# Causal attention's row maxima: the triangular mask moved from VectorE's reduction to bfloat16 matmuls on TensorE, and a bank ring reordered

## The diff under test

Before, VectorE read a diagonal tile with an instruction that adds a triangular table of -3e38 and takes the maximum. Now TensorE adds the mask in PSUM: behind the tile's score matmuls come, for each head, one bfloat16 matmul over 128 columns and one over 64 columns, each contracting 64 rows of constant matrices whose product is -80,000 where a key comes later than the query and 0 elsewhere. VectorE then takes a plain maximum of every tile. The constants come in one load of 128x7x128 floats and are cast to bfloat16 at the stage's start. In the ring, the sum z of the last iteration's second half now comes before the projection of q's second half, and VectorE's cast of that half is put behind the next t tile's reads, as the cast of k's second half already was.

```diff
-LOWEST = -3e38
+MASK_ROW, MASK_COL = 250.0, -320.0
...
-        ([EARLY[0]], [EARLY[1]], [EARLY[2]], [("q", 1), ("z", 1)]),
+        ([EARLY[0]], [EARLY[1]], [EARLY[2]], [("z", 1), ("q", 1)]),
...
-        later = sb("ca_later", [P, BT])
-        raw = sb("ca_raw", [P, P])
-        rows = sb("ca_rows", [P, P], BF16)
+        msk = sb("ca_msk", [P, 7, P])
+        mk = sb("ca_mk", [P, 7, P], BF16)
...
-                sp.dma_start(raw[:, :], a["c_max_rows"]).then_inc(s_c, 16)
-                sp.dma_start(later[:, :], a["c_later"]).then_inc(s_c, 16)
+                sp.dma_start(msk[:, :, :], a["c_masks"]).then_inc(s_c, 16)
...
-                        width = min(BT, (t + 1) * P - c * BT)
+                        width, diagonal = min(BT, (t + 1) * P - c * BT), c == t // TPB
                         for h, r in enumerate(HEADS):
-                            pe.matmul(PS[:, bank[h], 0:width], qb[r, t * P:(t + 1) * P], kb[r, c * BT:c * BT + width],
-                                      start=True, stop=True).then_inc(s_ring, 1)
+                            mm = pe.matmul(PS[:, bank[h], 0:width], qb[r, t * P:(t + 1) * P], kb[r, c * BT:c * BT + width],
+                                           start=True, stop=not diagonal)
+                            if not diagonal:
+                                mm.then_inc(s_ring, 1)
+                        if diagonal:
+                            for h, r in enumerate(HEADS):
+                                pe.matmul(PS[:, bank[h], width - P:width], mk[r, A0, :], mk[r, MX0, :], start=False, stop=False)
+                            for h, r in enumerate(HEADS):
+                                pe.matmul(PS[:, bank[h], width - HD:width], mk[r, A1, :], mk[r, MX1, HD:P],
+                                          start=False, stop=True).then_inc(s_ring, 1)
...
-                        mm = pe.matmul(PS[:, bank[h], off:BT], rows[r, :], MR[r, u, queries], start=False, stop=True)
+                        mm = pe.matmul(PS[:, bank[h], off:BT], mk[r, ON, :], MR[r, u, queries], start=False, stop=True)
...
-                            tile, to = PS[:, 5 + (num + h) % 3, 0:width], mh[:, h * KT + t, c:c + 1]
-                            if c == t // TPB:
-
-                                ins = dve.tensor_tensor_reduce(tile, tile, later[:, BT - width:BT], 1.0, LOWEST,
-                                                               ALU.add, ALU.max, to)
-                            else:
-                                ins = dve.tensor_reduce(to, tile, AX.X, ALU.max)
-                            ins.then_inc(s_bank[(num + h) % 3], 1)
+                            dve.tensor_reduce(mh[:, h * KT + t, c:c + 1], PS[:, 5 + (num + h) % 3, 0:width], AX.X,
+                                              ALU.max).then_inc(s_bank[(num + h) % 3], 1)
...
-                        dve.tensor_copy(rows[:, :], raw[:, :]).then_inc(s_set, 1)
+                        dve.tensor_copy(mk[:, :, :], msk[:, :, :]).then_inc(s_set, 1)
...
-                                if of[1] == ("k", 1):
+                                if of[1] in (("q", 1), ("k", 1)):
                                     late = of
```

More of the change, by code:

```diff
@@ L2119, in causal @@
         HEADS = [slice(HD * h, HD * (h + 1)) for h in range(2)]
+        A0, A1, SC0, SC1, MX0, MX1, ON = range(7)
         SETS = 2
@@ L2170, in _ @@
                     sp.wait_ge(s_mr[u], 16 * 2 * PARTS * ITERS // 2)
-                sp.wait_ge(s_c, 64)
+                sp.wait_ge(s_c, 48)
                 sp.wait_ge(s_w0, 16)
@@ L2257, in between @@
                     if k == 0:
-                        pe.wait_ge(s_c, 64)
+                        pe.wait_ge(s_c, 48)
                         pe.transpose(PS[:, 4, D:D + 3 * NP], braw[:, :], IDN[0:3 * NP, 0:3 * NP]).then_inc(s_bt, 1)
@@ L2451, in between @@
                     if k == 0:
-                        dve.memset(mh[:, :, :], LOWEST).then_inc(s_set, 1)
-                        dve.wait_ge(s_c, 64)
-                        dve.tensor_copy(rows[:, :], raw[:, :]).then_inc(s_set, 1)
+                        dve.memset(mh[:, :, :], -3e38).then_inc(s_set, 1)
+                        dve.wait_ge(s_c, 48)
+                        dve.tensor_copy(mk[:, :, :], msk[:, :, :]).then_inc(s_set, 1)
                         dve.wait_ge(s_bt, 1)
@@ L2511, in constants @@
         "c_blocks": np.kron(np.eye(2, dtype=np.float32), np.ones((HD, HD), np.float32)),
-        "c_max_rows": np.tile(np.repeat(np.arange(HD)[:, None] < PARTS, P, axis=1), (2, 1)).astype(np.float32),
-        "c_later": np.where(np.arange(BT)[None, :] - (BT - P) > np.arange(P)[:, None], LOWEST, 0.0).astype(np.float32),
+        "c_masks": masks(),
         "c_route": np.concatenate([E1 - np.arange(E1), P * np.arange(SEQ // P), np.arange(MAXT)]).astype(np.float32),
```

## The computation

```python
def _L1_attn_ref(x, W_qkv, b_qkv, W_out, b_out):
    qkv = x @ W_qkv + b_qkv
    ...
    scores = jnp.einsum('bqhi,bkhi->bhqk', Q, K) / jnp.sqrt(jnp.float32(HEAD_SIZE))
    mask = jnp.triu(jnp.full((S, S), -10000.0, dtype=scores.dtype), k=1)
    scores = scores + mask
    probs = jax.nn.softmax(scores, axis=-1)
    vals = jnp.einsum('bkhi,bhqk->bqhi', V, probs)
    vals = vals.reshape(B, S, NUM_HEADS * HEAD_SIZE)
    return vals @ W_out + b_out

x = L0_attn_x
x = x + 0.5 * _L0_ffn_ref(_layernorm(x, axis=-1), ...)
x = x + _L0_attn_ref(_layernorm(x, axis=-1), ...)
x = x + 0.5 * _L0_ffn_ref(_layernorm(x, axis=-1), ...)
x = x + 0.5 * _L1_ffn_ref(_layernorm(x, axis=-1), ...)
x = x + _L1_attn_ref(_layernorm(x, axis=-1), L1_attn_W_qkv, L1_attn_b_qkv, L1_attn_W_out, L1_attn_b_out)
x = x + 0.5 * _L1_ffn_ref(_layernorm(x, axis=-1), ...)
```

## The kernel as it stood

| what | value |
|---|---|
| time, median of 3 (lowest to highest) | 4312.76 us (4311.56 to 4314.61) |
| the profiled execution: its own time / its span | 4312.76 us / 4310.6 us |
| busy over the span: TensorE, VectorE, ScalarE, GpSimd | 3664.0, 3126.4, 2000.5, 1187.6 us |
| first and last start of a tile with a mask on VectorE (L2411) | 2909.2 us, 3933.1 us |
| z fill of two successive iterations (L2209) | 3410.79 us, 3443.01 us |
| L2411, VectorE add, mask and maximum, 512 wide, x1 | 0.69 us, then its accumulator read 0.13 us |
| L2414, VectorE maximum alone, 512 wide | mean 683 ns; two in a row 1.29 us |
| L2411, 128 wide | mean 313 ns, then the accumulator read, mean 140 ns |
| L2200, weight load of a t tile, 64x128 bfloat16 | 93 ns |
| L2397, cast of k on VectorE, 128x512 | mean 414 ns |

### Profiler output for the unedited kernel

One profiled execution on the slowest core, in us unless ns is written; L12 is line 12 of the kernel. 1 busy time (PEld: TensorE's weight loads), 2 busy tenths in 40 slices (PEclk: granted clock), 3 DMA queues, 4 the chain that ended last, 5 costly groups with the idle time before them and its releaser, 6 DMA issues. The chain is left out here.

```text
span 4310.6 us, 59958 instructions
## 1 busy us (share of the span) xinstructions
PE 3664.0 (85%) x20847; PEld 1626.9 (38%) x20847; DVE 3126.4 (73%) x7330; ACT 2000.5 (46%) x2982; POOL 1187.6 (28%) x1186
## 2 busy tenths in 40 slices
PE   6999999889789789999997874548999999998464
PEld 2222222254344422222224444544444444443464
DVE  7999999366666799999974664356767767765434
ACT  2677777521344337777773112323444444443132
POOL 1000000010312100000000114434666666666533
PEclk8999999999899879999998986778999999999587
DMA  4111111200300041111112012330000000000233
GB/s 119 56 54 52 49 52 50 91 25 1 105 1 1 24 106 49 52 52 54 53 38 100 1 46 73 87 90 2 2 2 2 2 2 2 2 2 17 83 100 93
DMA packets 326956, 192.82 MB, mean 45 GB/s; under 512 B 168606, under 2 KB 282066, under 8 KB 326658
## 3 DMA queue, kind: packets, MB, share of 16 engines
q1 hardware_dynamic: 310594, 155.14, 13.4%
q0 software_dynamic: 14336, 33.58, 2.7%
q10 hardware_dynamic: 1728, 0.28, 0.0%
HBM read 119.74 MB, written 67.90 MB: 44 GB/s over the span
## 5 line engine op out<-in xcount | busy, mean ns | idle before, releaser
L774 DVE TENSOR_REDUCE ra_mh<-PS 128x1 f32<-128x512 f32 x2048 | 1300.1, 683 | 21.3 <-PE PS L640 9.6
L722 ACT ACTIVATE ra_p<-PS 128x1024 f32<-128x1024 f32 x1024 | 994.2, 1021 | 436.4 <-PE PS L648 436.0
L657 PE MATMUL PS<-ra_p,ra_va 128*32 128x512 f32 x4096 | 563.8, 605 | 0.3
L648 PE MATMUL PS<-ra_q,ra_k 75*128 75x512 bf16 x2048 | 537.2, 383 | 3.8 <-ACT ra_p L722 1.5
L610 POOL DMA_DIRECT2D o_heads<-rp_rot x128 | 67.4, 531 | 1482.7 <-ACT rp_rot L730 1482.7
L2336 ACT ACTIVATE ca_p<-PS 128x1024 f32<-128x1024 f32 (+3 forms) x384 | 304.8, 811 | 357.9 <-PE PS L2235 355.9
L2386 POOL TENSOR_TENSOR ca_s<-ca_s,ca_p 128x1024 f32<-128x1024 f32 (+3 forms) x256 | 412.3, 1611 | 75.4 <-ACT ca_p L2336 54.8
L640 PE MATMUL PS<-ra_ko,ra_qo 48*128 48x512 bf16 x1024 | 408.0, 398 | 24.1 <-DVE ra_mh L774 24.1
L640 PE MATMUL PS<-ra_k,ra_q 48*128 48x512 bf16 x1024 | 407.1, 398 | 16.6 <-DMA ra_qo<-q_parts 16.0
L640 PEld LDWEIGHTS PS<-ra_k,ra_q 48*128 48x128 bf16 x1024 | 94.9, 93 | 656.0 <-DVE ra_mh L774 537.4
L2231 PE MATMUL PS<-ca_q,ca_k 64*128 64x512 f32 (+3 forms) x1536 | 318.5, 495 | 0.0
(11 more groups left out here) (261 smaller groups left out, 5582.2 us busy)
## 6 DMA issues: line engine op xcount, KB each, us to landing
ra_k<-k_parts SPq DMA_DIRECT2D x128, 144.0 KB
ra_q<-q_parts SPq DMA_DIRECT2D x128, 144.0 KB
o_heads<-rp_rot POOLq DMA_DIRECT2D x128, 128.0 KB
ao_ot<-o_heads SPq DMA_DIRECT2D x16, 1024.0 KB
f_xg<-expert_tokens SPq DMA_DIRECT2D x56, 256.0 KB, 3.3
expert_outputs<-f_yb SPq DMA_DIRECT2D x56, 256.0 KB, 2.1
expert_tokens<-X SPq DMA_DIRECT2D x28, 256.0 KB, 3.7
q_parts<-rp_parts SPq DMA_DIRECT2D x48, 128.0 KB, 2.4
```

The costliest lines, as they stand in the source:

```text
L648: mm = pe.matmul(PS[:, j, :], K[0:KROWS, ub, j, (step % KT) * P:(step % KT + 1) * P], Q[0:KROWS, ub, j, (step // KT) * BT:(step // KT + 1) ...
L657: mm = pe.matmul(PS[VW * j:VW * (j + 1), 4, :], VA[:, ub, step % KT, j, :], PR[:, s % 2, j, :], start=(s % KT == 0), stop=(s % KT == KT - ...
L722: act.activation(PR[:, s % 2, PH * pair:PH * (pair + 1), :], PS[:, PH * pair:PH * (pair + 1), :], ACT.Exp, scale=float(DH) ** -0.5).then_i ...
L774: dve.tensor_reduce(mh[:, pair, KT * odd + t, h:h + 1], PS[:, bank, :], AX.X, ALU.max).then_inc(s_max, 1)
```

## A guess before measuring

TensorE was taken to set the attention stage's pace, busy 923.54 of 950 us. Per iteration 1.0 - 0.1 + 0.6 = 1.5 us, times 32 is 48 us: predicted 4359 us, range 4332 to 4386, slower 0.92.

## Measured

New time over old: 1.0104, so slower.

The changed kernel takes 4360.65 us, median of 4 runs (4352.40 to 4364.09), against 4313.68 us for the kernel before (4311.56 to 4315.63). The ratio is 1.0104, with a 95% interval of 1.0091 to 1.0116: about 45 us slower. The profiled execution has a span of 4352.5 us, 41.9 us over the 4310.6 us of before.

The account below looks back on a forecast made before the run.

Parts of the forecast that it names:

- The masks' price: Diagonal tiles on TensorE: four short mask matmuls each cost an estimated 0.12 us a tile, 1.0 us an iteration.
- the wait for ScalarE's z read: TensorE waits 0.54 us there anyway; about 0.1 us of an iteration's mask cost was to fall into it.
- the second mask pair's weight load: Second pair, 64 columns, on TensorE: its other weights load in 93 ns, which may not hide behind so short a matmul.
- The late cast: Fill behind tile t=3: q's cast after both reads moves it some 0.8 us, 0.6 us an iteration without t=3's mask.
- VectorE's shorter reads: VectorE's plain maxima, 0.65 against 0.69 us a tile, give little back, since TensorE rarely waits for VectorE.
- the opening of the stage: Attention stage's opening, where TensorE does wait for VectorE: shorter reads and the masks were to roughly cancel.
- The rival: Masks hide wholly; shorter reads remove the 0.22 us fill waits and the opening's, 7 to 10 us: 4304 us; faster 0.04.

## Afterwards

### Why the prediction came out right

In what follows an iteration is one pair of heads of one sequence. A t tile is a small bfloat16 score product (t=0 to t=7, eight of them with a mask) that serves only the row maxima; TensorE fills it and VectorE reads it. z is a sum that TensorE also makes and ScalarE reads.

**What made it slower.** Two causes of nearly the same size, both on TensorE's path in a stage where TensorE is busy 97% of the time. The mask matmuls alone, with the old order, gave a ratio of 1.0039 (medians 4337.8 against 4317.9 us on that chip, 0.65 us an iteration). The new order alone (z ahead of q, and q's cast behind two reads), with VectorE still masking, gave 1.0047 (4340.6 us, 0.90 us an iteration), by making TensorE wait 1.27 us for a cast in 31 iterations. Both together gave 1.0104 (4360.7 against 4313.7 us), 1.48 us on an iteration of 32.23, 43.6 us over the loop.

**The masks' price.** I had estimated 0.12 us a tile and 1.0 us an iteration, 0.1 of it hidden in the wait for ScalarE's z read, so 0.9 on the path. In the trace of the changed kernel the tiles became 0.08 to 0.17 us longer, together 0.97 us beside the tile in front of that wait (t=4), whose mask vanished in it (the wait went from 0.54 to 0.45 us). The size was nearly right, the reason not quite: I had suspected that the second mask pair's weight load would show. It hides wholly, the pairs start 0.05 and 0.03 us apart. The rest, 0.08 us, is paid once, where float32 scores follow a tile of 256 columns or more; ahead of the product with V the masks cost 0.08 to 0.10 us in all. The float32 matmuls' own first weight load starts only 0.03 us ahead of them behind a mask, against 0.11 us before at t=5, and what it no longer hides is about this 0.08. With every mask issued twice an iteration grew by 0.66 us, not by another 0.97.

The Trainium skill, "TensorE: Matmul & The Clock Gate", section "Back-to-back issue gap", puts an isolated gap at N/2.4 + 2.5 ns, 56 ns for 128 columns, and a floor of about 25 ns up to 64 columns. The trace agrees, with starts 0.05 to 0.06 and 0.03 us apart, though here each such gap holds a pair, one matmul on either half of the rows. The same section gives about 81 ns for each matmul in a sustained stream of loads and matmuls of 128 columns; in this case's runs the pairs do not show that.

**The late cast.** I had said that the fill behind tile t=3 would move by about 0.8 us, because both reads of t=3 and the cast of q now stand ahead of it. It moved by 0.85 us (1.43 to 2.28 us after t=3's fill): 0.17 us are t=3's mask, and TensorE's wait there went from 0.22 to 0.90 us, 0.68 where I had 0.6. Either half of the reordering is enough to make TensorE wait: with the cast put back early, but z still ahead of q, it waited 0.57 us at most of these fills and the program took 4345.7 us; with the ring put back and the cast still late it waited the same 0.90 us and took 4363.3 (4317.9 for the kernel before on that chip). With both put back and the masks kept the wait was gone.

**VectorE's shorter reads.** I had said that they would give little back. With the plain maximum alone, and no mask anywhere, the program took 4313.2 us against 4316.5, a ratio of 0.9997 (0.9986 to 1.0007). VectorE's 26 us less of busy time there came out as idle time, and so did the 45 us less of the whole change.

**What was missed, and cancelled.** The sum for an iteration, 1.0 - 0.1 + 0.6 = 1.5 us, met the measured 1.48 partly by luck. The masks on the path came to 0.98 instead of 0.9 and the late cast to 0.68 instead of 0.6; against these 0.16 us stands a term of 0.15 us that I had left out: with z ahead of q's projection, the stretch from the product with V up to t=3 takes TensorE 2.71 instead of 2.87 us. The 48 us for the loop came out 4 us too long. There are 31 distances between 32 iterations, and three iterations of the kernel before were 0.65 us longer than the rest, which the changed kernel no longer has; I had read one iteration only. The same terms added to the 4312.8 us of before give 4361, where I wrote 4359. For the opening of the stage I had the terms cancel. In the two profiled executions it became 1.6 us shorter, from VectorE's first instruction of the stage to the first float32 score matmul (2897.1 to 2945.7 us before, 2897.9 to 2944.9 after); one execution of each does not show more than that the change there is small.

**The rival.** The kernel would have become faster if the masks had hidden wholly and the 0.22 us wait ahead of the fill behind t=3 had gone. With the masks alone, in the old order, the wait did go: that fill came 1.30 us after t=3's instead of 1.43 + 0.17, and these 0.30 us are why 0.97 us of masks cost only 0.65 there. But the masks do not hide: TensorE's idle time was at two places of an iteration, and only the tiles next to these, t=4 and t=3, could use it.

### What to carry to other kernels

Work moved from an engine with slack to the one that is 97% busy cost its full start-to-start time, and something more at the work behind it, except for the pieces that fall right before a wait that is there anyway. Ahead of a reordering, look for the last consumer in the chain: an order that put a 0.4 us cast behind 1.3 us of reads cost as much (a ratio of 1.0047) as 1,024 additional matmuls (1.0039). And read a dozen iterations, not one: the distances between them show both the rule and its exceptions.

### What the runs showed of the hardware that was not expected

- A 128x512 cast from float32 to bfloat16 on VectorE, SBUF to SBUF, did not share with a GpSimd instruction that was already running: it outlasted it. In the kernel before, 66 of the 128 casts of q and k ran beside none and took 0.41 to 0.43 us; the other 62 began during a GpSimd addition (one a selection), took 0.62 to 2.02 us, and ended 0.27 to 0.29 us after it. Who starts first matters: in the changed kernel 30 casts of q had a GpSimd selection begin 0.1 us after them and still took 0.42 us; there the selection took 0.59 us instead of its usual 0.41 and ended 0.26 to 0.27 us after the cast. By contrast, with the new order alone such a selection began 0.05 us ahead of the cast, which took 0.64 us. VectorE's plain 512-wide maxima over PSUM, which in the kernel before ran beside GpSimd work for about a third of their time, took 0.677 to 0.692 us each. The Trainium skill, "SBUF — State Buffer", section "Terms", says that VectorE and GpSimd arbitrate for a shared port pair that is held for a whole instruction, and that the loser fully blocks; these rows agree.
- Two bfloat16 matmuls on the two halves of the rows, 128 columns each and with new weights each, started 0.05 to 0.06 us before the next pair at a granted clock of 1.00; pairs of 64 columns 0.03 us. Their weight loads of 94 ns (mean) did not show.
- After such short bfloat16 pairs the float32 score matmuls took 0.94 instead of 0.86 us for the same 512 columns, once, whether four or eight masks stood ahead. Behind a t tile of only 128 columns (t=0) they took 0.91 us before the change already. In each of these cases 0.97 us passed from the start of their first weight load to the end of the group, and the load started 0.02 to 0.03, 0.06 and 0.11 us ahead of them: the less work stood in front, the less of it was hidden.
